# Moving the value matmuls of a key tile between two score matmuls of the next tile

## The diff under test

The call that issues the values of key tile k - 1 stood behind all four score matmuls of tile k. It now stands inside the loop over the four heads, behind the second score matmul and the maximum chunks sent with it. The last tile's values stay where they were. Buffers, banks and waits are the same.

```diff
                             for m in range(sent, upto):
                                 max_chunk1(unit + 1, m)
                             sent = upto
-                        if k:
-                            values1(unit, k - 1, done, tiles)
+                            if k and i == 1:
+                                values1(unit, k - 1, done, tiles)
                         if following and k == nk - 1:
                             max_rows1(unit + 1)
                     values1(unit, nk - 1, done, tiles)
```

## The program it belongs to

```python
def cross_attn(x, ctx, qw, kw, vw, ow, ob):
    q = linear(x, qw).reshape(Bq, Nq, H, DH)
    k = linear(ctx, kw).reshape(Bq, Nk, H, DH)
    v = linear(ctx, vw).reshape(Bq, Nk, H, DH)
    scale = DH ** (-0.5)
    sim = jnp.einsum('bihd,bjhd->bhij', q, k) * scale
    attn = jax.nn.softmax(sim, axis=-1)
    out = jnp.einsum('bhij,bjhd->bihd', attn, v).reshape(Bq, Nq, D)
    return linear(out, ow, ob)

x = cross_attn(layernorm(x, ln1_g, ln1_b), layernorm(x, ln1_g, ln1_b), q1_w, k1_w, v1_w, o1_w, o1_b) + x
x = cross_attn(layernorm(x, ln2_g, ln2_b), context, q2_w, k2_w, v2_w, o2_w, o2_b) + x
x = geglu_ff(layernorm(x, ln3_g, ln3_b), ff1_w, ff1_b, ff2_w, ff2_b) + x
```

## The kernel as it stood

| | |
|---|---|
| time, median of 3 runs | 3319.51 us (3319.46 to 3328.98) |
| profiled execution: its own time, its span | 3328.48 us, 3326.7 us |
| PE busy | 2882.8 us (87%) |
| DVE busy | 2270.0 us (68%) |
| ACT busy | 1215.4 us (37%) |
| mean granted TensorE clock | 0.885 |

### Its profile

One profiled execution on the slowest core, in us unless ns is written; L12 is line 12 of the kernel. 1 busy time (PEld: TensorE's weight loads), 2 busy tenths in 40 slices (PEclk: granted clock), 3 DMA queues, 4 the chain that ended last, 5 costly groups with the idle time before them and its releaser, 6 DMA issues.

```text
span 3326.7 us, 41727 instructions
## 1 busy us (share of the span) xinstructions
PE 2882.8 (87%) x12388; PEld 1712.0 (51%) x12388; DVE 2270.0 (68%) x3919; ACT 1215.4 (37%) x2228; POOL 359.4 (11%) x252
## 2 busy tenths in 40 slices
PE   4799997789799998778889999768979999977987
PEld 3677762222477775222257777322337777622224
DVE  3798857686378874668638885668835888566862
ACT  0233324256223332416513333333642333242561
POOL 3895000100000000020000000002000000001000
PEclk7899997689889998768989999777988999977898
DMA  7000003311000002223010000321201000033210
GB/s 235 13 3 6 0 3 87 64 36 21 24 13 6 3 1 62 44 48 55 1 33 7 6 0 1 73 56 31 49 1 33 7 6 0 3 87 64 35 21 26
DMA packets 89636, 105.26 MB, mean 32 GB/s; under 512 B 13862, under 2 KB 78187, under 8 KB 89136
## 3 DMA queue, kind: packets, MB, share of 16 engines
q1 hardware_dynamic: 88944, 102.52, 13.3%
q0 software_dynamic: 512, 0.53, 0.1%
HBM read 79.00 MB, written 23.47 MB: 31 GB/s over the span
## 4 chain that ended last, share of the span: by engine, by line
PE 59%; DVE 19%; issue 11%; SPq 4%; DMA 3%; ACT 2%; DVEq 0%; POOL 0%; ACTq 0%; POOLq 0%
DVE nmp L1133 8%; PE ps L816 4%; PE ps L582 3%; PE ps L583 3%; PE ps L611 3%; PE ps L568 3%; PE ps L614 3%; PE ps L615 3%; PE ps L599 3%; PE ps L613 3%; PE ps L612 3%; PE ps L602 3%; PE ps L601 3%; PE ps L603 3%; PE ps L600 3%
## 5 line engine op out<-in xcount | busy, mean ns | idle before, releaser
L896 ACT ACTIVATE pt<-ps 128x512 f32<-128x512 f32 x1088 | 564.7, 605 | 322.3 <-PE ps L754 321.6
L1133 DVE TENSOR_REDUCE nmp<-ps 128x1 f32<-128x401 f32 x1024 | 508.6, 566 | 106.8 <-PE ps L724 104.1
L724 PE MATMUL ps<-ks,qs 96*128 96x401 bf16 (+1 forms) x1280 | 458.3, 415 | 122.2 <-DMA qs<-scr_q 71.0
L840 ACT ACTIVATE pt<-ps 128x512 f32<-128x512 f32 x416 | 248.6, 598 | 854.8 <-PE ps L603 795.2
L754 PE MATMUL ps<-qs,ks 104*128 104x512 bf16 x1088 | 403.2, 418 | 31.2 <-DVE qs L1142 21.8
L1017 DVE TENSOR_TENSOR acc<-acc,pt 128x512 f32<-128x512 f32 x384 | 275.1, 716 | 211.1 <-ACT ph L841 201.9
L773 PE MATMUL ps<-pt,vg 128*32 128x512 f32 x2176 | 319.6, 654 | 42.8 <-DVE on L1150 38.2
L724 PEld LDWEIGHTS ps<-ks,qs 96*128 96x128 bf16 x1280 | 132.0, 105 | 368.2 <-DVE nmp L1133 134.8
L1019 DVE TENSOR_TENSOR pl<-pt,ph 128x512 fp32r<-128x512 f32 x416 | 301.2, 724 | 0.0
L754 PEld LDWEIGHTS ps<-qs,ks 104*128 104x128 bf16 x1088 | 104.1, 102 | 372.2 <-ACT pt L896 208.6
L990 DVE TENSOR_REDUCE nmp<-ps 128x1 f32<-128x402 f32 x512 | 271.2, 567 | 9.2 <-PE ps L583 4.5
(11 more groups left out here) (209 smaller groups left out, 4257.2 us busy)
## 6 DMA issues: line engine op xcount, KB each, us to landing
scr_kx<-stk SPq DMA_DIRECT2D x8, 1201.5 KB, 5.1
ks<-scr_kx SPq DMA_DIRECT2D x96, 100.1 KB, 3.4
ks<-scr_kx SPq DMA_DIRECT2D x96, 100.0 KB, 5.1
abuf<-scr_a SPq DMA_DIRECT2D x34, 256.0 KB, 2.6
ks<-scr_k SPq DMA_DIRECT2D x96, 64.0 KB, 3.1
qs<-scr_q SPq DMA_DIRECT2D x96, 64.0 KB, 2.9
qs<-scr_qx SPq DMA_DIRECT2D x96, 64.0 KB, 2.9
cn<-in_ctx SPq DMA_DIRECT2D x5, 1152.0 KB
```

The lines of the kernel that those rows point to most:

```text
L724: pe.matmul(bank(4 + n % 4, kn), qs[p][0:MROW, i, span(P * q, P)], ks[p][0:MROW, i, span(k0, kn)], start=True, stop=True).then_inc(s["w1_f ...
L896: sc.activation(pt[:, n % 8, :], ps[:, score_bank(unit, n), :], ACT.Exp, scale=DH1 ** -0.5) \
L1133: dve.tensor_reduce(dst, ps[:, 4 + n % 4, 0:m], AX.X, ALU.max, negate=True) \
```

## Expected

The prediction took ScalarE to set the pace in the last group of each attention and VectorE in the other groups. Its sum was 3319.5 + 36 + 5, about 3361 us, range 3335 to 3384.

## Timing with the edit

Change in run time: +0.7%.

The kernel became slower: 3349.07 us median of 20 runs (3331.36 to 3360.34) against 3326.16 us of before (3316.36 to 3335.91), ratio 1.007, 95% interval 1.0058 to 1.0083. That is 23 us, 19 to 28 by the interval. A later comparison of the same two kernels gave 1.0098 (1.0068 to 1.0127).

A forecast was written before the change was run, and what follows sets the result against it.

The forecast's parts named there:

- The main cause: Last group of each attention: ScalarE waits some 0.5 us per tile, period 2.58 us, 0.6 us more; 36 us in all.
- The groups with maximum work: Groups other than the last: VectorE sets the pace, 3.00 us a tile; ScalarE's 0.94 us idle lets later scores fit.
- the second term of the sum: Start of 12 cross groups: two scores, some 0.4 us, fall behind the values and delay the first maximum; about 5 us.
- the self groups with a next group: Self attention groups other than the last: paced by VectorE too, so nothing was counted.
- The forecast's way to a faster kernel: TensorE's 94.2 us ahead of values waiting for exponentials: a third, 31 us, goes, giving 3288 us; faster 0.06.

## Review

### Why the prediction was right, and where its sum was off

Slower was forecast, by 41 us, at 3361 us in a range of 3335 to 3384; measured were 3349 us, 23 us (19 to 28) over the kernel before. The kernel is slower because in the last group of each attention ScalarE now runs out of scores once per key tile: it stands 0.50 us, a tile takes 2.56 us instead of 1.97 us, and in the profiled execution these eight groups took 33.9 us more.

**The main cause, right in kind and size.** The forecast said that the loss comes from the last group of each attention, where there is no maximum work and ScalarE sets the pace. The way from the last exponential of a tile to the first one that TensorE can feed behind the values was counted as 1.00 us of values and 0.50 us to the next exponential, against two exponentials in hand, 0.99 us; that made a tile 2.58 us instead of 1.97 us, and 36 us in all. The trace shows the 2.56 us and 33.9 us above (VectorE's wait for these groups' results rose from 141.5 to 175.5 us), and 1.48 us for the way counted as 1.50 us; the granted clock was 1.00 in the tiles compared, before and after. With the move made in these groups alone the kernel took 1.0092 times as long, 30.6 us more; with the move made in all other groups alone it took 0.9992 times as long (0.9976 to 1.0008), which is the same. How much ScalarE has in hand is what counts: with the values behind the third score of a tile, three in hand, a tile took 2.07 us and the kernel 10.6 us more; behind the first score, one in hand, 3.05 us and 67 us more. A fixed cost of interrupting the scores would have been the same at each place.

**The groups with maximum work, right for the steady part.** The forecast said that VectorE goes on setting the pace there, with its reductions gapless. They are: 14 in 7.05 us and 3.00 us to a tile, as before, though ScalarE has the same two in hand, since a tile there is longer than its loop.

**The step that failed is the second term of the sum**: 5 us more in the cross groups with a next group, because at their start two scores fall behind the values and were to delay the first maximum chunk, some 0.4 us in each. In the trace these twelve groups took 10.7 us less instead. In the second and third cross group of an attention the two scores do fall behind: TensorE stands 2.58 us ahead of the values until VectorE frees their bank, where it stood 1.38 to 1.60 us. But the first chunk (line 724) does not hang on them. It waits for the transfer that brings the queries of the next group, and did so before. The start of one such group in the kernel before:

```profile
1526.93 1.94 PE L773 MATMUL ps<-pt,vg 128*32 128x512 f32 x8 [1.60 <-DVE on L1150]
...
1530.60 0.85 PE L724 MATMUL ps<-ks,qs 96*128 96x401 bf16 x2 [1.19 <-DMA qs<-scr_qx]
```

and in the changed kernel:

```profile
1534.68 1.93 PE L773 MATMUL ps<-pt,vg 128*32 128x512 f32 x8 [2.58 <-DVE on L1150]
...
1538.50 0.51 PE L724 MATMUL ps<-ks,qs 96*128 96x401 bf16 x2 [0.50 <-DMA qs<-scr_qx]
```

The wait for the transfer was 0.66 to 2.06 us in all eight such groups before and 0.33 to 1.19 us in seven of the eight after, so the two scores came out of idle time; the first chunk started 9.47 to 10.42 us into the group before and 9.63 to 10.35 us after. In the first cross group it came earlier, at 6.55 to 6.83 us instead of 7.03 to 7.43 us.

The forecast also left out TensorE's clock. At the start of the second and third cross group the granted clock falls to half (1.2 of 2.4 GHz), in or just behind TensorE's wait for the bank, and how long it stays there (10.2 us in one such group of the kernel before, 3.4 us in the same group of the changed one) moves the length of the group by more than two scores do. In the kernel before these groups took 44.7 to 47.0 us at a granted clock of 0.93 to 0.89, and in the changed one the second groups took 43.6 to 44.2 us at 0.96. In three profiles with the move in these groups (two of the change, one with the move there alone) nine of twelve second groups took 43.6 to 44.3 us at 0.96 and three 45.6 to 45.7 us at 0.93; in four profiles without it none of sixteen took less than 44.9 us or stood above 0.93. So the gain comes with the clock, and the move makes it frequent but not sure; by what way was not settled. At an equal clock of 0.92 to 0.93 a second group took 44.9 to 45.6 us without the move and 45.6 to 45.7 us with it, so a few tenths of a microsecond may be lost underneath.

**Nothing was counted for the self groups with a next group**, since VectorE sets the pace there too, and there the trace has 7.4 us more: VectorE's wait for their chunks rose from 49.6 to 58.8 us. This goes with the move and not with the clock alone: with the move made in the groups with a next group alone that wait was 56.0 us, with the move in the last groups alone 51.8 us; and at the same granted clock of 0.80 a first self group took 15.4 us with the values in the old place and 16.1 to 16.2 us in the new one. Why the chunks come later was not tested.

In sum: 33.9 us in the last groups, 7.4 us more in the self groups and 10.7 us less in the cross groups make 30.6 us in the attention groups of the profiled execution; its span was 19.0 us longer, so stretches that the change does not touch came out 11.6 us shorter. A second comparison of the same kernels gave 33 us (23 to 42), so between 23 us and this the runs do not decide how much the smaller effects give back.

**The forecast's way to a faster kernel did not come about.** It took a third off the 94.2 us that TensorE spends waiting for exponentials ahead of values. That wait rose to 112.0 us: the values were asked for earlier, but the exponentials came no earlier.

### What to carry to other kernels

When an instruction that needs the newest result of another engine is moved forward in an in-order queue, count what that engine still has in hand at the new place, and hold it against the whole way back to it: the wait, the moved work, the next feeding instruction. As long as the work in hand is clearly longer, the place is free; below that each unit of work fewer costs its full time in every round. The same move can be free in one stage and costly in the next, so it belongs under the condition (here: which engine sets the pace) that makes it free.

### What the runs showed of the hardware

The way from the start of a score matmul of 512 columns to the start of the exponential that reads it was 0.43 us behind a stop (1630.14 to 1630.57 us in the changed kernel, at a granted clock of 1.00); the record gives the matmul itself 0.39 us, with a modelled end. An exponential of 512 columns is shown 0.60 us long when alone, but a train of them advances by 0.49 to 0.50 us, so a stop costs about 0.1 us on top of the gap (0.50 us of standing made a tile 0.59 us longer). The Trainium skill, page "ScalarE: Activation LUTs", section "What ACT_TABLE_LOAD costs", states 186 ns + 0.833 ns per element and an overlap of about 93 ns between neighbours; an estimate from it is 0.61 us alone and 0.52 us in a train, a little above what the trace has, and the trace decides.

TensorE's clock in unchanged work moved more than the smaller effects under study: the last self groups took 13.1 us in all four batches at a granted clock of 1.00 in one kernel (the move in the groups with a next group alone) and 14.5 to 15.9 us at 0.78 to 0.88 in the kernel before, with the same instructions.
